# Four weight loads issued by ScalarE in heads 5 to 10 instead of by SyncE after the last row of maxima

## The chip, the cores and the metric

The kernel runs on all eight cores of one Trainium2 chip. Each core computes 128 of the 1,024 token rows of the output (two batches of 512) and exchanges nothing with the others. The metric is the device time of one execution in microseconds, which is that of the slowest core.

## The reference

One decoder layer in float32 on x of 2 x 512 x 128. It adds three parts to the residual:

```python
x = x + attn(layernorm(x), Wq, Wk, Wv, Wo)             # 16 heads of 64, 4 key heads, rotary and ALiBi
x = x + xattn(layernorm(x), ctx, mask, W_q, W_k, W_v, W_o, b_o)   # 8 heads, 32 context rows
x = x + ffn(layernorm(x), ...)

def ffn(x, ...):
    x = x + msa(ln(x, ln1_w, ln1_b), w_qkv, w_proj)     # 16 heads of 8
    x = x + moe(ln(x, ln2_w, ln2_b), gate_w, gate_b, w1, w2)   # 8 experts, the best one by argmax
    return x
```

The layer norms subtract the mean and divide by the root of the variance plus 1e-5. msa needs all 512 rows of its batch, and so do the keys and values of the first attention; the experts are only needed for the core's own 128 rows.

## The kernel before

Every core holds the 512 rows of its batch in SBUF as four tiles of 128 (xres), its own tile first. The stages follow each other: the first attention over all 512 rows and 16 heads, the cross attention, the keys and values and the 16 small heads of msa, then the gate and the experts for the first tile.

Each engine has a queue written out by hand. For the first attention all engines walk the same list, PLAN, and take what is theirs. Its entries are ("proj", "swap", "cos", "sin", "add", "hi", "lo") for the making of the q and k operands of ten jobs, ("sq", n, t) for a score matmul of head n (TensorE L533) whose row maximum VectorE takes (L924), ("m", n) for carrying the 512 maxima of head n into a row of the operand, ("st", n, t) for the transposed scores of head n and key tile t (TensorE L564, L565) and their exp on ScalarE (L1204, into probs), ("sum", n) for adding the exps on GpSimd (L1319), and ("pv", "den", "rc", "norm", "wo", "res") for the output of a pair of heads. "sq" runs about one head ahead of "st".

The score banks alternate, so score matmul number k waits for exp number k - 2 (semaphore a_exp). Score (n, 0) also waits for the row of maxima of head n (a_mdma) and for the q operands of its pair (a_q).

SyncE issues all DMAs. At the start: the inputs and the first weights. Along PLAN: the q operands of a job, copied from SBUF to SBUF as six DMAs of 128 KB (L412, L420); the row of maxima of each head from 1 on (L399); rows of positions; and, one in each head from 6 on, nine small later loads (L439). After the whole of PLAN come w1 in two halves, w2 and w_msa (L444, L447, L449), then the output.

After PLAN, ScalarE waits for w2 (e_w2), copies it rounded into w2hi (L1222, four copies), and goes on with the cross attention, where its first work is the copy of the transposed layer norm (L1228). GpSimd waits for all ten later loads by one semaphore:

```python
pool.wait_ge(s_later, N_LATER)                                  # N_LATER = 16 * 10; w_msa counts as one
nc.gpsimd.tensor_copy(maskf[:], mask8[:]).then_inc(x_mask, 1)   # L1331
...
nc.gpsimd.memset(qfull[:, MG:2 * MG].bitcast(F32), 0.0)...      # L1335
for f in range(2):
    pool.wait_ge(s_stat, 2 + f)
    ...
    nc.gpsimd.tensor_tensor(rstd[:, 0, both], ...pow)           # L1339
```

s_stat is raised by VectorE with vareps (L979), two tiles at a time. VectorE then waits for rstd and computes xnorm (L983), TensorE transposes it (L650), and so on. w_msa is stored where prepw was (prep_w is read by ("prep", 0) and ("prep", 1); p_done says that this is over), w1 where w_rest was (whi, wlo are made from it), w2 where the position rows auxr are (a_qaux says that they have been read). keep_warm is a helper that lets TensorE multiply ones into an idle bank.

Of the kernel before, what the change touches and what calls it, by code (L numbers as in the profile page):

```python
# [28 lines left out]
E, HID = 8, 512  # L29
# [34 lines left out]
def job_of(g, p):  # L64
    return JOBS.index(("q", g, p))
# [13 lines left out]
LATE = 2  # L79
ROWS_PE = 1  # L80
LATER_AT = 6


def attention_plan():
# [114 lines left out]
def decoder_kernel(nc, x, mask, first_w, rest_w, cos_sin, w_v, wo_att, aux_q, aux_k, prep_w, prep_ctx, bo_x, ln_cols, w_msa, w_mv, w_proj, split_cols, gate_w, gate_b, expert_id, w1, w2, out):  # L199
    ctx = ExitStack()  # L200
    with ctx:  # L201
        def sb(name, shape, dt=F32):
            return ctx.enter_context(nc.sbuf_tensor(name, shape, dt))

        def sem(name):
            return ctx.enter_context(nc.semaphore(name))
# [20 lines left out]
        w1s = warena[:].rearrange("p (e h) -> p e h", e=E)  # L227
        w2s = sb("w2s", [P, HT, E * D])
# [36 lines left out]
        wm = prepw[:].rearrange("p a h d -> p (a h d)").rearrange("p (g n c) -> p g n c", g=MG, n=2)  # L265
# [31 lines left out]
        def den_bank(p):  # L297
            return MISC[turn(("den", p))[0]] if p < PAIRS - 2 else ROWB
# [4 lines left out]
        s_later, s_wv, s_wo = sem("s_later"), sem("s_wv"), sem("s_wo")  # L303
# [4 lines left out]
        a_whi, a_wlo = sem("a_whi"), sem("a_wlo")  # L308
# [6 lines left out]
        a_qaux = [sem(f"a_qaux{s}") for s in range(2)]  # L315
# [5 lines left out]
        p_blk, p_done = sem("p_blk"), sem("p_done")  # L321
# [12 lines left out]
        e_w1, e_w2, e_w2hi, e_w2lo = (sem(f"e_{n}") for n in ("w1", "w2", "w2hi", "w2lo"))  # L334
# [38 lines left out]
        @block.sync  # L373
        def _(sp):
            xv = x.rearrange("(t p) d -> p t d", p=P)
            for half in range(2):
                sp.dma_start(xres[:, 2 * half:2 * half + 2], xv[:, 2 * half:2 * half + 2]).then_inc(s_x[half], 16)
            sp.dma_start(idnw[:], first_w).then_inc(s_w[0], 16)
            sp.dma_start(cossin[:], cos_sin).then_inc(s_const, 16)
            sp.dma_start(auxk[AUX:MROW + 1], aux_k).then_inc(s_aux_in, 16)  # L380
            sp.dma_start(auxq, aux_q.rearrange("s r h l -> (s r) h l")).then_inc(s_aux_in, 16)
            sp.dma_start(w_rest, rest_w).then_inc(s_w[1], 16)
            sp.dma_start(wvs[:], w_v).then_inc(s_wv, 16)
            sp.dma_start(prepc[:], prep_ctx).then_inc(s_prep, 16)
            sp.dma_start(prepw[:], prep_w).then_inc(s_prep, 16)

            def position_rows(g):
                s = g % 2
                if g >= 2:
                    sp.wait_ge(a_st, QT * G * (g - 1))  # L390
                else:
                    sp.wait_ge(s_zero, 1)
                    sp.wait_ge(s_auxr, 1)
                sp.dma_start(qaux[AUX:AUX + 4, G * s:G * s + G].bitcast(F32), auxr[4 * g:4 * g + 4]).then_inc(a_qaux[s], 16)

            def maximum_row(n):

                sp.wait_ge(a_mx, QT * n + QT)
                sp.dma_start(qaux[MROW:MROW + 1, n % SLOTS].bitcast(F32).rearrange("o (q t) -> o q t", t=QT),  # L399
                             mneg[:, n % 2].bitcast(F32)).then_inc(a_mdma[n % 2], 16)  # L400

            def high_operands(i):

                g, p = JOBS[i][1:]
                if g >= 2:
                    sp.wait_ge(a_st, QT * (G * (g - 2) + 2 * p + 2))
                sp.wait_ge(a_hi, i + 1)
                for dst in (qaux, qfull):
                    for j in range(2):
                        half, u = slice(HD * j, HD * j + HD), G * (g % 2) + 2 * p + j  # L410
                        if (i, j) != (0, 0) or dst is qfull:
                            sp.dma_start(dst[0:HD, u].bitcast(F32), qhi[half, i % 2].bitcast(F32)).then_inc(a_qh[i] if dst is qaux else a_q[i], 16)  # L412

            def low_operands(i):

                g, p = JOBS[i][1:]
                sp.wait_ge(a_lo[i], 1)
                for j in range(2):
                    half, u = slice(HD * j, HD * j + HD), G * (g % 2) + 2 * p + j
                    sp.dma_start(qfull[HD:P, u].bitcast(F32), qlo[half, i % 2].bitcast(F32)).then_inc(a_q[i], 16)  # L420

            position_rows(0)
            position_rows(1)
            later = [(lncols, ln_cols), (wproj, w_proj), (splitc, split_cols), (gatew, gate_w), (wmv, w_mv)]
            later += [(dst, src.partition_broadcast(P)) for dst, src in ((box, bo_x), (gateb, gate_b), (eid, expert_id), (mask8, mask))]
            for e in PLAN:
                if e[0] == "hi" and JOBS[e[1]][0] == "q":
                    high_operands(e[1])
                elif e[0] == "lo" and JOBS[e[1]][0] == "q":
                    low_operands(e[1])  # L430
                    if e[1] == job_of(1, 0):
                        sp.dma_start(wos[:], wo_att).then_inc(s_wo, 16)
                elif e[0] == "m" and e[1] >= ROWS_PE:
                    maximum_row(e[1])
                elif e in (("st", G - 1, QT - 1), ("st", 2 * G - 1, QT - 1)):
                    position_rows(e[1] // G + 2)
                elif e[0] == "st" and e[2] == 1 and LATER_AT <= e[1] < LATER_AT + len(later):
                    dst, src = later[e[1] - LATER_AT]
                    sp.dma_start(dst[:], src).then_inc(s_later, 16)  # L439
            sp.wait_ge(a_whi, 2)  # L440
            sp.wait_ge(a_wlo, 2)
            for c in range(2):
                half = slice(c * E // 2, (c + 1) * E // 2)
                sp.dma_start(w1s[:, half], w1.rearrange("e d h -> d e h")[:, half]).then_inc(e_w1, 16)  # L444
            sp.wait_ge(a_qaux[0], 32)
            sp.wait_ge(a_qaux[1], 32)
            sp.dma_start(w2s[:], w2).then_inc(e_w2, 16)  # L447
            sp.wait_ge(p_done, 2)
            sp.dma_start(wm, w_msa).then_inc(s_later, 16)  # L449

            sp.wait_ge(e_acc, 1)
            sp.dma_start(out, acc[:, 0]).then_inc(s_out, 16)
            sp.wait_ge(s_out, 16)
# [671 lines left out]
        def _(act):  # L1125
# [20 lines left out]
            def attention(e):  # L1146
# [62 lines left out]
                elif kind == "denout":  # L1209
# [3 lines left out]
                        act.wait_ge(a_rc, QT * p)  # L1213
                    nc.scalar.copy(dsb[:], den_bank(p)[:]).then_inc(a_dens, 1)  # L1214

            for e in PLAN:
                attention(e)


            act.wait_ge(e_w2, 16)  # L1220
# [231 lines left out]
```

## Time and profile before

| what | value |
|---|---|
| median of 3 runs | 214.82 us (214.15 to 215.7) |
| the profiled execution | 214.62 us |
| its spans on the eight cores | 205.2 to 212.8 us, core 7 the longest |
| TensorE matmul busy | 192.8 us (91%) |
| VectorE busy | 150.0 us (70%) |
| ScalarE busy | 108.6 us (51%) |
| GpSimd busy | 104.5 us (49%) |
| mean DMA rate | 70 GB/s |

The span goes from the first to the last instruction of a core; the time of the execution has what lies around it as well. The rows and the page are those of core 7. Times in the timelines are from the start of that core's own span. A row of the timeline merges instructions of one line that follow each other (x2 is two of them) and gives start, length, engine and line, and in brackets how long the engine sat idle before it and for whom. SPq is the DMA queue of SyncE: the row is the time that an issue took, not the transfer.

### The profile page before, as it was taken

What the parts mean: (1) busy time and instruction counts of PE and PEld (TensorE: products, weight loads), DVE (VectorE), ACT (ScalarE), POOL (GpSimd) and SP (SyncE); (2) the same over time, 40 slices, a digit from 0 to 9 for tenths busy, and PEclk for the clock granted to TensorE, in tenths of its full rate; (3) what the DMA queues carried; (4) which work ended last, traced back from release to release, by engine and by line L of the source; (5) the groups of instructions that cost most, each with busy time, mean ns of one, the idle gap of its engine ahead of it and who ended that gap; (6) DMA issues with size and microseconds to landing.
All of it is one profiled execution on the core that took longest, in us unless ns stands there. A gap on an engine that the chain in (4) does not pass through costs nothing. (4 is left out here: it accounts for less than half of the span.)

```text
span 212.8 us, 3379 instructions; the slowest of 8 cores (205.2 to 212.8 us)
## 1 busy us (share of the span) xinstructions
PE 192.8 (91%) x1233; PEld 127.5 (60%) x1233; DVE 150.0 (70%) x272; ACT 108.6 (51%) x193; POOL 104.5 (49%) x86
## 2 busy tenths in 40 slices
PE   8489989999999899999999999927998899987994
PEld 8367767645466445564564554815995544466994
DVE  1468859887899979899989786625867886126324
ACT  2358896778875676655345443071223376750020
POOL 7233566579468875857875746066012890001000
PEclk9758999999999999999999999995799999999999
DMA  5983264651006431504200079800000000000000
GB/s 110 230 217 73 53 148 100 154 129 25 0 5 146 100 70 26 125 5 106 65 1 1 1 224 346 313 11 3 0 0 3 0 0 3 0 3 0 0 5 12
DMA packets 10349, 14.97 MB, mean 70 GB/s; under 512 B 4091, under 2 KB 5243, under 8 KB 10172
## 3 DMA queue, kind: packets, MB, share of 16 engines
q1 hardware_dynamic: 10332, 14.75, 27.9%
q8 instruction: 10, 0.16, 0.3%
q14 instruction: 7, 0.06, 0.1%
HBM read 8.36 MB, written 0.07 MB: 40 GB/s over the span
## 5 line engine op out<-in xcount | busy, mean ns | idle before, releaser
L1204 ACT ACTIVATE probs<-bank 128x512 f32<-128x512 f32 x64 | 37.5, 600 | 28.4 <-PE bank L565 27.7
L1319 POOL TENSOR_TENSOR psums<-psums,probs 128x512 f32<-128x512 f32 x32 | 44.9, 1405 | 8.9 <-ACT probs L1204 7.0
L924 DVE TENSOR_REDUCE mneg<-bank 128x1 fp32r<-128x512 f32 x64 | 42.0, 672 | 10.2 <-PE bank L533 9.6
L533 PE MATMUL bank<-khaux,qaux 96*128 96x512 f32 x64 | 29.1, 463 | 2.4 <-DVE mneg L924 1.0
L572 PE MATMUL bank<-probs,vst 128*64 128x512 f32 x128 | 30.8, 604 | 0.0
L564 PE MATMUL bank<-qaux,khaux 97*128 97x512 f32 x64 | 28.6, 446 | 0.5 <-ACT probs L1204 0.5
L626 PE MATMUL bank<-onesb 128*128 128x128 bf16 x360 | 26.6, 234 | 1.2 <-DVE onesb L834 1.1
L1319 POOL TENSOR_TENSOR psums<-probs 128x512 f32<-128x512 f32 x16 | 20.4, 1276 | 12.1 <-ACT probs L1204 12.1
L626 PEld LDWEIGHTS bank<-onesb 128*128 128x128 bf16 x360 | 24.1, 107 | 3.4 <-DVE onesb L834 1.1
L565 PE MATMUL bank<-qfull,klohi 128*128 128x512 f32 x64 | 25.5, 399 | 0.0
L533 PEld LDWEIGHTS bank<-khaux,qaux 96*128 96x128 f32 x64 | 19.6, 309 | 9.8 <-DVE mneg L924 5.6
L564 PEld LDWEIGHTS bank<-qaux,khaux 97*128 97x128 f32 x64 | 12.1, 190 | 18.1 <-issue 13.2
L936 DVE RECIPROCAL rden<-dsb 128x128 f32<-128x128 f32 x24 | 22.1, 932 | 0.9 <-ACT dsb L1214 0.9
L1167 ACT COPY rope_s<-bank 32x512 f32<-32x512 f32 x32 | 18.5, 577 | 3.6 <-PE bank L508 3.2
L572 PEld LDWEIGHTS bank<-probs,vst 128*64 128x64 f32 x128 | 7.8, 136 | 13.8 <-issue 10.4
L1310 POOL TENSOR_TENSOR qlo<-qk,qhi 128x512 fp32r<-128x512 f32 x7 | 8.9, 1278 | 11.7 <-ACT qhi L1183 11.7
L1049 DVE TENSOR_REDUCE mmax<-bank 128x1 fp32r<-128x512 f32 x16 | 10.9, 689 | 3.2 <-PE bank L709 3.1
L565 PEld LDWEIGHTS bank<-qfull,klohi 128*128 128x128 f32 x64 | 12.2, 190 | 1.4
L1268 ACT ACTIVATE probs<-bank 128x512 f32<-128x512 f32 x16 | 9.5, 595 | 3.3 <-PE bank L726 3.2
L709 PE MATMUL bank<-qfull 128*128 128x512 f32 x16 | 8.2, 521 | 1.2 <-DVE mmax L1049 1.2
L1359 POOL TENSOR_TENSOR rstd<-vareps,minus_half 128x1 f32<-128x1 f32 x1 | 0.6, 553 | 16.8 <-DVE vareps L1073 16.8
L915 DVE TENSOR_TENSOR qk<-rope_c,rope_s 128x512 f32<-128x512 f32 x10 | 8.5, 852 | 0.1
(194 smaller groups left out, 311.8 us busy)
## 6 DMA issues: line engine op xcount, KB each, us to landing
qfull<-qhi SPq DMA_DIRECT2D x16, 128.0 KB, 2.4
qfull<-qlo SPq DMA_DIRECT2D x16, 128.0 KB, 2.4
warena<-in_w SPq DMA_DIRECT2D x2, 1024.0 KB, 10.0
w2s<-in_w SPq DMA_DIRECT2D x1, 2048.0 KB, 18.2
qaux<-qhi SPq DMA_DIRECT2D x15, 128.0 KB, 2.3
cossin<-in_cos_sin SPq DMA_DIRECT2D x1, 512.0 KB, 7.3
warena<-in_rest_w SPq DMA_DIRECT2D x1, 512.0 KB, 9.4
prepw<-in_prep_w SPq DMA_DIRECT2D x1, 512.0 KB, 11.2
```

The costliest lines, as they stand in the source:

```text
L533: nc.tensor.matmul(MAXB[t % 2][:], qaux[0:MROW, u].rearrange("k (q t) -> k t q", t=QT)[:, t], khaux[0:MROW, g], start=True, stop=True).the ...
L564: nc.tensor.matmul(STB[t % 2][:], khaux[0:MROW + 1, g, keys], qaux[0:MROW + 1, u], start=True, stop=False)
L565: nc.tensor.matmul(STB[t % 2][:], klohi[:, g, keys], qfull[:, u], start=False, stop=True).then_inc(a_st, 1)
L572: ins = nc.tensor.matmul(OUTB[HD * j:HD * j + HD, :], vst[:, t, p // 2], probs[:, (2 * p + j) % 4, t], start=(t == 0), stop=(t == QT - 1))
L626: nc.tensor.matmul(idle[:, 0:P], onesb[:], onesb[:], start=True, stop=True)
L924: nc.vector.tensor_reduce(mneg[:, n % 2, t:t + 1], MAXB[t % 2][:], AX.X, ALU.max, negate=True).then_inc(a_mx, 1)
L936: nc.vector.reciprocal(rden[:, cols], dsb[:, cols]).then_inc(a_rc, 1)
L1049: nc.vector.tensor_reduce(mmax[:, n:n + 1], MAXB[n % 2][:], AX.X, ALU.max, negate=True).then_inc(m_mx, 1)
L1167: ins = nc.scalar.copy(rope_s[dst, i % 2], mb[src, :])
L1204: nc.scalar.activation(probs[:, n % 4, t], STB[t % 2][:], ACT.Exp, scale=HD ** -0.5).then_inc(a_exp, 1)
L1268: nc.scalar.activation(probs[:, i // QT, i % QT], score_bank(i // QT, i % QT)[:], ACT.Exp, scale=DK ** -0.5).then_inc(m_exp, 1)
L1319: ins = nc.gpsimd.tensor_tensor(sums, probs[:, n % 4, 0] if t == 1 else sums, probs[:, n % 4, t], ALU.add)
```

## The change

The four DMAs leave the end of SyncE's queue. ScalarE issues them on its own DMA queue, each after the third exp of a head: the halves of w1 in heads 5 and 6, w_msa in head 8, w2 in head 10. The waits that keep them from overwriting what is still read move along with them (a_whi is met by ScalarE's own order).

```diff
+WEIGHTS_AT = (5, 6, 8, 10)
...
-            sp.wait_ge(a_whi, 2)
-            sp.wait_ge(a_wlo, 2)
-            for c in range(2):
-                half = slice(c * E // 2, (c + 1) * E // 2)
-                sp.dma_start(w1s[:, half], w1.rearrange("e d h -> d e h")[:, half]).then_inc(e_w1, 16)
-            sp.wait_ge(a_qaux[0], 32)
-            sp.wait_ge(a_qaux[1], 32)
-            sp.dma_start(w2s[:], w2).then_inc(e_w2, 16)
-            sp.wait_ge(p_done, 2)
-            sp.dma_start(wm, w_msa).then_inc(s_later, 16)
...
+            def expert_weights(n):
+                if n == 0:
+                    act.wait_ge(a_wlo, 2)
+                if n < 2:
+                    half = slice(n * E // 2, (n + 1) * E // 2)
+                    act.dma_start(w1s[:, half], w1.rearrange("e d h -> d e h")[:, half]).then_inc(e_w1, 16)
+                elif n == 2:
+                    act.wait_ge(p_done, 2)
+                    act.dma_start(wm, w_msa).then_inc(s_later, 16)
+                else:
+                    for s in range(2):
+                        act.wait_ge(a_qaux[s], 32)
+                    act.dma_start(w2s[:], w2).then_inc(e_w2, 16)
+
             for e in PLAN:
                 attention(e)
+                if e[0] == "st" and e[2] == 2 and e[1] in WEIGHTS_AT:
+                    expert_weights(WEIGHTS_AT.index(e[1]))
```

## Rows read from the trace of the kernel before

**Rows 1.** Waits of core 7: engine, waiting work, releaser: us in total, times, longest

```profile
POOL maskf L1331 <- DMA prepw<-in_w_msa: 8.7, 1, 8.7
ACT qaux L1222 <- DMA w2s<-in_w: 6.5, 1, 6.5
...
PE bank L650 <- DVE xnorm L983: 4.2, 1, 4.2
```

**Rows 2.** Timeline of core 7, SyncE's queue, VectorE and GpSimd, 121 to 144 us

```profile
121.94 1.15 SPq L449 DMA_DIRECT2D prepw<-in_w_msa  x1
...
139.52 0.17 DVE L979 TENSOR_SCALAR vareps<-meanvar 128x2 f32<-128x2 f32 x1
140.29 0.21 POOL L1331 CAST maskf<-mask 128x32 f32<-128x32 uint8 x1 [8.71 <-DMA prepw<-in_w_msa]
...
142.63 1.39 POOL L1339 TENSOR_TENSOR rstd<-vareps,minus_half 128x2 f32<-128x2 f32 x2
143.38 1.28 DVE L983 TENSOR_SCALAR xnorm<-xres,meanvar,rstd 128x128 f32<-128x128 f32 x4 [3.69 <-POOL rstd L1339]
```

**Rows 3.** Spans and mean granted TensorE clock of the cores

```profile
core 0: 212.2 us, clock 0.976
...
core 4: 205.2 us, clock 0.992
...
core 6: 207.7 us, clock 0.992
core 7: 212.8 us, clock 0.959
```

**Rows 4.** Timelines of VectorE: core 4 (two rows), core 0 (two), core 6 (one)

```profile
137.24 0.17 DVE L979 TENSOR_SCALAR vareps<-meanvar 128x2 f32<-128x2 f32 x1
137.60 1.28 DVE L983 TENSOR_SCALAR xnorm<-xres,meanvar,rstd 128x128 f32<-128x128 f32 x4 [0.19 <-POOL rstd L1339]
...
139.51 0.17 DVE L979 TENSOR_SCALAR vareps<-meanvar 128x2 f32<-128x2 f32 x1
143.50 1.28 DVE L983 TENSOR_SCALAR xnorm<-xres,meanvar,rstd 128x128 f32<-128x128 f32 x4 [3.82 <-POOL rstd L1339]
...
140.14 1.28 DVE L983 TENSOR_SCALAR xnorm<-xres,meanvar,rstd 128x128 f32<-128x128 f32 x4 [0.70 <-POOL rstd L1339]
```

**Rows 5.** Stretches: engines busy, granted clock, DMA share, GB/s; core 7, last row core 4

```profile
97.00:103.00 6.00, 6.00 (x25) 2.56 (x26) 5.96 (x9) 2.41 (x5) 5.84 (x5) 1.00 0.56 127
...
130.00:135.00 5.00, 5.00 (x38) 3.49 (x36) 1.17 (x3) 0.59 (x1) 1.58 (x1) 1.00 1.10 367
...
145.00:150.00 5.00, 4.54 (x14) 3.12 (x15) 2.17 (x4) 1.00 (x2) 3.17 (x4) 0.50 0.01 3
...
140.00:145.00 5.00, 4.54 (x64) 4.09 (x63) 4.68 (x8) 1.09 (x3) 2.38 (x3) 1.00 0.01 3
```

**Rows 6.** The page's DMA issues: count, KB each, median us from issue to landing

```profile
w2s<-in_w SPq DMA_DIRECT2D x1, 2048.0 KB, 18.2
...
qaux<-mneg SPq DMA_DIRECT2D x15, 2.0 KB, 2.0
```

**Rows 7.** Timeline of core 7: issue of row 8, and the score (8,0)

```profile
74.75 0.59 SPq L399 DMA_DIRECT2D qaux<-mneg  x1
...
79.01 0.50 PE L564 MATMUL bank<-qaux,khaux 97*128 97x512 f32 x1
```

**Rows 8.** Timeline of core 7 around head 10, row 12 and score (12,0)

```profile
97.13 1.09 ACT L1204 ACTIVATE probs<-bank 128x512 f32<-128x512 f32 x2
...
99.24 2.72 SPq L420 DMA_DIRECT2D qfull<-qlo  x2
...
99.99 0.40 PE L564 MATMUL bank<-qaux,khaux 97*128 97x512 f32 x1
...
102.01 0.58 SPq L399 DMA_DIRECT2D qaux<-mneg  x1
...
105.27 0.50 PE L564 MATMUL bank<-qaux,khaux 97*128 97x512 f32 x1
```

## The prediction

> **What bounds the kernel now.** First read the spans of the eight cores [rows 3]: core 7 (212.8 us) and core 0 (212.2) end last, core 4 is at 205.2 with the same program. The time is that of the slowest core, so the question is what cores 7 and 0 have that core 4 has not. The page's stripes say that TensorE is busy almost without a gap to about 138 us, so in the attention stage the matmul stream is the bound and the order of the loads doesn't show. Then the list of waits of core 7 [rows 1] gives two waits that end with a DMA: GpSimd stood 8.7 us until w_msa had landed, ScalarE 6.5 us until w2 had. TensorE's wait of 4.2 us for xnorm is in the same place.
>
> The timeline of core 7 [rows 2] tells which of them is on the path. The last vareps of the second layer norm (DVE L979) begins at 139.52 and ends at 139.69. All that is then needed is the power on GpSimd (L1339). But GpSimd's queue stands at L1331, where it waits for the ten later loads; the last of these was issued at 121.94 and lets it go at 140.29. It does the mask and the clearing of qfull, and comes to L1339 only at 142.63. xnorm begins at 143.38. ScalarE's wait for w2 is beside this: its copy of xnT waits for the transposes of xnorm anyway. So the chain is: SyncE sends w1, w2 and w_msa only behind the last row of maxima, w_msa is the last of 4.7 MB, and everything from the layer norm on is late by it.
>
> The other cores are a natural experiment [rows 4]. On core 4 vareps ends at 137.41 and xnorm begins 0.19 us later: its loads landed in time. On core 0 vareps ends at 139.68 and xnorm waits to 143.50. On core 7 the gap is 143.38 - 139.69 = 3.69.
>
> From xnorm to the end of the span, again with [rows 3]: core 4 205.2 - 137.60 = 67.6; core 6 207.7 - 140.14 = 67.6; core 7 212.8 - 143.38 = 69.4; core 0 212.2 - 143.50 = 68.7. Core 6 was late too, but not by so much, and lost nothing after it. Core 7 lost a further 1.85 us. The stretches say where [rows 5]: from 145 to 150 core 7's granted TensorE clock was 0.50, which is the lower of its two levels (1.2 GHz), after TensorE had stood for 4.2 us [rows 1]; core 4, which did not stand, kept 1.00 in the same work.
>
> **The change part by part.** Taken out: four DMAs (two halves of w1, w2, w_msa) behind the last row of maxima on SyncE, with their waits. Nothing else is behind them on SyncE but the output. Added: the same four on ScalarE, after the third exp of heads 5, 6, 8 and 10. Both users (L1331 and L1222) are reached at about 132 us, and the last load is now issued at about 98 us.
>
> Gain, step 1: the wait at the layer norm. Without it GpSimd does the mask and the clearing right after its last sum at about 132 us, while it is idle, and L1339 follows vareps as on core 4. xnorm on core 7 then begins at 139.69 + 0.19 = 139.88 instead of 143.38: 3.50 us. Core 0: 139.87 instead of 143.50, 3.63 us. ScalarE's four copies of w2 (3.9 us) fall into its idle time from 132.5, before the first copy of xnT, which they don't hold up. What is late next is vareps itself, that is the last sums, denominators and residuals of attention, which no load touches.
>
> Gain, step 2: the clock. TensorE's gap shrinks from 4.2 us to under 1, as on core 4, so I take the tail of core 4: 67.57 us, a gain of 1.85 us on core 7 and 1.1 on core 0. Ends: 0 (the clock falls all the same) and 1.85. Core 4 and core 6 speak for the full value.
>
> New spans: core 7 139.88 + 67.57 = 207.45, core 0 139.87 + 67.57 = 207.44; the others work out at 205.2 to 206.9. So the slowest core gives back 212.8 - 207.45 = 5.35 us.
>
> Cost, step 3: ScalarE's time to issue. A DMA issue on SyncE took 0.58 (L399 at 102.01) to 1.15 us (L449, into a full queue) [rows 2, 8]; no ScalarE issue is in this trace, so these are the ends. Each delays the fourth exp of its head (in head 5 the copy of otsb too). In head 10 the exps (10,2) and (10,3) end at 97.13 + 1.09 = 98.22, and the first that needs the latter is the score matmul (11,1) at 99.99 [rows 8]: 1.77 us of cover against 0.6 to 1.15. This stands for four; the other three have 1.7, 2.4 and 2.5 us. The two waits inside (a_qaux, p_done) were met long before. I take 0. Without cover it would be 4 x 0.6 to 4 x 1.15, 2.3 to 4.6 us. ScalarE's delay can't help anything, so the lower end is 0.
>
> Cost, step 4: the other queue's transfers. The loads leave a time in which the DMA engines were needed for nothing urgent and enter one in which they carry the q operands (six DMAs of 128 KB in a job, SBUF to SBUF) and the rows of maxima, which the score matmuls wait for. A row takes 2.0 us to land [rows 6]. Row 12 is issued at 102.01 behind SyncE's two slow issues of qlo (2.72 us), lands at 104.0, and score (12,0) begins at 105.27 [rows 8]: only 1.27 us of cover. w2 will be issued at about 98, just when the six transfers of job 9 drain; from 97 to 103 the engines are at 0.56 already [rows 5]. Row 8 is issued at 74.75, lands at 76.75 and is needed at 79.01 [rows 7]: 2.26 us of cover, with the second half of w1 issued at about 71, among the transfers of job 7.
> Lower end: 0, if the drain isn't slowed. Below nothing it can't be, for no transfer on SyncE becomes shorter. Fair sharing: the drain that remains, about 98.3 to 101, takes twice as long, so SyncE and row 12 are 2.7 us later: 2.7 - 1.27 = 1.4 us of stall; row 8 stays inside its cover. Upper end: all of w2 goes first. 2.1 MB at the 367 GB/s of the stretch from 130 to 135 [rows 5] is 5.7 us: 5.7 - 1.27 = 4.4 us; for row 8, 1.05 MB, 2.9 - 2.26 = 0.6 us. Together 0 to 5.0. TensorE has no slack in this stretch, so a stall counts in full. The rows before show transfers of one queue only; I take the middle between no slowing and fair sharing, 0.7 us, as the drain already ends a microsecond before the row is issued.
>
> The Trainium skill speaks against the change here: "DMA: Bandwidth & Descriptors", section "Issuing engines are not separate DMA queues", says that DMAs started by different engines run on the same 16 engines and interleave, and that a second issuing engine only saves time on the sequencer. By that rule alone the second queue gives nothing, and the earlier time of issue gives it all; that is also how my sum is made. No trace of before has two such queues. The same page, section "Queues, rings and completion order", lets an engine drain a whole packet of one ring before it turns to the next; by that the sum would lean towards the upper end of step 4, which is rival (a).
>
> **How the numbers follow.** The profiled execution took 214.62 us, 1.82 more than its slowest span, and the median of the three runs is 214.82, 0.20 more. 207.45 + 1.82 + 0.20 = 209.47 without costs; with 0.7 of step 4, 210.2.
>
> **The rivals.** (a) The rows are late for real: w2 goes ahead of most of job 9 and row 12, stall 2 to 4.4 us, 211.5 to 213.9, say 212.7. For it: 1.27 us of cover and the long issues of qlo. Against: rows and w2 sit in different rings. (b) The clock isn't given back, as it falls on whatever gap is left: 1.85 us more, 212.0. For it: core 0 lost 1.1 us and core 7 1.85 after nearly the same wait, so the loss doesn't follow the wait alone. Against: cores 4 and 6. (c) Slower than before: in the loads of before, w2 took 18.2 us to land [rows 6], from about 120.8 to 139.0, and w_msa was there at 140.3 [rows 2]; 4.7 MB in 18.5 us are 255 GB/s, when all cores loaded at once. At that rate w2 takes 8.2 us, a half of w1 4.1. If both hold SyncE's ring back for all that time, row 12 is 8.2 - 1.27 = 6.9 late and row 8 1.8: 8.7 us, 218.2. It decides from 5.35 us of stalls on. Against it: small transfers would have to stand wholly behind another ring. (d) It doesn't do what it says: w2 or w_msa isn't what L1331 waits for. Then nothing changes, 214.8. Only w_msa landed that late, and the box, mask and others had been issued before, so 2 in 100. (e) Nothing is slowed and the early cores show a bonus: below 209.2.
>
> Chances: forecast (209.2 to 211.4) 0.60, (a) 0.16, (b) 0.08, (c) 0.04, (d) 0.02, (e) 0.10. The range takes in (a) to its middle and (b), and half of (e): 208.8 to 212.9. A measurement of this kernel tells about 1% from no change, 212.7 and 217.0 are the bounds: faster the forecast, (e), (b) and half of (a), 0.86; within 1% the rest of (a), (d) and a mild (c), 0.11; slower 0.03.
>
> **What the profile after would show.** Step 1: L1331 starts at about 132, L1339 within 0.2 us of vareps, xnorm within 0.4 of it, on all cores; no wait of ScalarE for w2. Step 2: clock 1.00 at 140 to 155 on each core, and 67.6 us from xnorm to the end. Step 3: four DMA issues on ScalarE of 0.5 to 1.2 us, the score matmuls behind them not moved. Step 4: scores (8,0) and (12,0) not over 1 us after the row of their time before; vareps on core 7 at 139.7 plus the stall. I am wrong if vareps moves by more than 1.5 us, or if the tail from xnorm stays at 69.

## The result, and the profile after

The changed kernel takes 221.44 us (median of 4 runs, 221.12 to 222.51), the kernel before 214.69 in the same runs: 1.032 times as long, 95% interval 1.029 to 1.036. Forecast were 210.2 us and 208.8 to 212.9. A run in which one half of the chip was slow is left out of every number here: of the second experiment below this leaves one run in five, of the first eight in ten, of the eighth three in four.

In the profiled execution (221.36 us) core 0 is the slowest, and a second DMA queue is there:

```profile
span 219.6 us, 3378 instructions; the slowest of 8 cores (212.4 to 219.6 us)
...
q10 hardware_dynamic: 1344, 4.72, 8.1%
```

Line numbers have moved by some lines: L555 is the score matmul, L400 the row of maxima. The waits of core 0, to be read against [rows 1], where GpSimd waited longest for w_msa:

```profile
POOL rstd L1346 <- DVE vareps L970: 5.2, 1, 5.2
...
PE bank L555 <- DMA qaux<-mneg: 7.0, 1, 7.0
...
PE bank L555 <- issue: 2.7, 1, 2.7
```

The waits for w_msa and w2 are gone, and GpSimd waits for vareps, as it should. In their place TensorE waits for a row of maxima in the midst of attention. The end of attention and the layer norm on core 0, to be read against [rows 2, 4]:

```profile
143.72 0.21 POOL L1338 CAST maskf<-mask 128x32 f32<-128x32 uint8 x1
...
151.88 0.17 DVE L970 TENSOR_SCALAR vareps<-meanvar 128x2 f32<-128x2 f32 x1
152.02 0.60 DVE L974 TENSOR_SCALAR xnorm<-xres,meanvar,rstd 128x128 f32<-128x128 f32 x2
```

xnorm follows vareps at once, and from there to the end it is 219.6 - 152.02 = 67.6 us, at a granted clock of 1.00: steps 1 and 2 came out to a tenth or two. But vareps ends at 152.05 and not at 139.68. So all of the loss lies before it. The timeline of core 0 (SPq and ACTq are the issues of SyncE and ScalarE) shows the two places. First heads 6 to 8, with the halves of w1; the issues at 66.21 and 72.68 are those of rows 7 and 8, the scores at 67.55, 73.97, 79.69 and 82.31 are (6,3), (7,0), (7,2) and (8,0):

```profile
62.28 0.45 ACTq L1212 DMA_DIRECT2D warena<-in_w  x1
...
66.21 0.60 SPq L400 DMA_DIRECT2D qaux<-mneg  x1
...
67.55 0.39 PE L555 MATMUL bank<-qaux,khaux 97*128 97x512 f32 x1
...
72.68 0.59 SPq L400 DMA_DIRECT2D qaux<-mneg  x1
...
73.97 0.47 PE L555 MATMUL bank<-qaux,khaux 97*128 97x512 f32 x1 [2.69 <-issue]
...
79.69 0.50 PE L555 MATMUL bank<-qaux,khaux 97*128 97x512 f32 x1
...
82.31 0.50 PE L555 MATMUL bank<-qaux,khaux 97*128 97x512 f32 x1
```

Then heads 10 to 12, with w2. The issue at 105.54 is that of row 12, score (12,0) is the one at 115.65:

```profile
99.60 0.35 ACTq L1219 DMA_DIRECT2D w2s<-in_w  x1
...
105.54 0.60 SPq L400 DMA_DIRECT2D qaux<-mneg  x1
...
106.75 0.39 PE L555 MATMUL bank<-qaux,khaux 97*128 97x512 f32 x1
115.65 0.76 PE L555 MATMUL bank<-qaux,khaux 97*128 97x512 f32 x1 [7.02 <-DMA qaux<-mneg]
...
119.94 0.40 PE L555 MATMUL bank<-qaux,khaux 97*128 97x512 f32 x1
```

The DMA issues of rows 7, 8 and 12, of w2 and of the first operands of job 9, with us from issue to landing in the last column, against [rows 6]:

```profile
qaux<-mneg SPq DMA_DIRECT2D x1, 2.0 KB, 7.7
...
qaux<-mneg SPq DMA_DIRECT2D x1, 2.0 KB, 8.1
...
qaux<-mneg SPq DMA_DIRECT2D x1, 2.0 KB, 9.9
...
w2s<-in_w ACTq DMA_DIRECT2D x1, 2048.0 KB, 14.0
...
qaux<-qhi SPq DMA_DIRECT2D x2, 128.0 KB, 12.2
```

Row 7 landed at 66.21 + 7.7 = 73.9, and score (7,0) started at 73.97. Row 12 landed at 105.54 + 9.9 = 115.4, and score (12,0) started at 115.65. The loads ahead of them had landed about 2 us before: the first half of w1 after 9.4 us, at 71.7, and w2 at 99.60 + 14.0 = 113.6. So a row of 2 KB landed only behind a load of 1 or 2 MB that had been issued 4 to 6 us before it. The stretches of core 0, columns as in [rows 5]:

```profile
102.00:105.00 3.00, 3.00 (x16) 1.58 (x14) 2.96 (x6) 1.19 (x2) 2.84 (x3) 1.00 1.11 279
105.00:108.00 3.00, 3.00 (x14) 1.55 (x12) 2.48 (x5) 1.28 (x3) 2.12 (x3) 1.00 0.88 290
108.00:111.00 3.00, 0.63 (x4) 0.00 (x0) 1.88 (x2) 0.29 (x1) 2.32 (x2) 1.00 1.00 251
111.00:114.00 3.00, 0.00 (x0) 0.00 (x0) 0.00 (x0) 0.00 (x0) 0.00 (x0) 0.83 0.81 148
...
116.00:121.00 5.00, 5.00 (x19) 4.37 (x19) 1.53 (x3) 1.74 (x4) 0.46 (x1) 0.62 0.00 0
```

From 102 to 114 the engines moved 3 x (279 + 290 + 251 + 148) GB/s = 2.9 MB: w2 (2.1) and job 9 (0.8), and next to nothing else. They were full until both had drained, and the row came with the rest. Behind each of the two stalls TensorE's granted clock was low for some us (0.72 on average from 74 to 80, 0.62 from 116 to 121).

The same scores of core 0 in the kernel before, (6,3), (7,0), (7,2), (8,0), (11,3), (12,0), (12,2), behind the issue of row 7:

```profile
66.17 0.55 SPq L399 DMA_DIRECT2D qaux<-mneg  x1
...
68.34 0.39 PE L564 MATMUL bank<-qaux,khaux 97*128 97x512 f32 x1
71.99 0.50 PE L564 MATMUL bank<-qaux,khaux 97*128 97x512 f32 x1
...
76.17 0.50 PE L564 MATMUL bank<-qaux,khaux 97*128 97x512 f32 x1
...
78.79 0.50 PE L564 MATMUL bank<-qaux,khaux 97*128 97x512 f32 x1
...
103.25 0.40 PE L564 MATMUL bank<-qaux,khaux 97*128 97x512 f32 x1
105.05 0.50 PE L564 MATMUL bank<-qaux,khaux 97*128 97x512 f32 x1
107.53 0.40 PE L564 MATMUL bank<-qaux,khaux 97*128 97x512 f32 x1
```

That gives the account of core 0. Each piece is how much later the changed kernel is at that point, less how much later it already was at the point before:

| piece | us |
|---|---|
| ahead at (6,3): 67.55 - 68.34 | -0.79 |
| stall at (7,0), row 7: (73.97 - 71.99) + 0.79 | +2.77 |
| lower clock to (7,2): (79.69 - 76.17) - 1.98 | +1.54 |
| nothing to (11,3): (106.75 - 103.25) - 3.52 | -0.02 |
| stall at (12,0), row 12: (115.65 - 105.05) - 3.50 | +7.10 |
| lower clock to (12,2): (119.94 - 107.53) - 10.60 | +1.81 |
| from there to vareps: 12.37 - 12.41 | -0.04 |
| from vareps to the end: 67.55 - 72.52 | -4.97 |
| sum, 219.6 - 212.2 | +7.4 |

The other cores show the same with other sizes: score (12,0) stood for row 12 on all eight, 6.3 to 7.0 us on cores 0, 3, 5 and 7 and 3.7 to 4.4 on the other four, and (7,0) stood 2.5 to 3.3 us on cores 0, 1, 3, 5 and 7. Why the cores differ isn't shown.

### The profile page after: what moved, and what is told of

Read it like the earlier page. It is cut to its first block and busy times, and to the rows that moved or that the text cites. A ratio compares the mean times of both kernels' runs of the same rounds, so it can differ in the third digit from the quotient of the medians.

```text
span 219.6 us, 3378 instructions; the slowest of 8 cores (212.4 to 219.6 us)
## 1 busy us (share of the span) xinstructions
PE 192.5 (88%) x1233; PEld 127.1 (58%) x1233; DVE 150.5 (69%) x272; ACT 108.5 (49%) x193; POOL 104.6 (48%) x86
## 5 line engine op out<-in xcount | busy, mean ns | idle before, releaser
L555 PE MATMUL bank<-qaux,khaux 97*128 97x512 f32 x64 | 29.3, 458 | 10.2 <-DMA qaux<-mneg 7.0
L524 PE MATMUL bank<-khaux,qaux 96*128 96x512 f32 x64 | 29.6, 471 | 3.0 <-DVE mneg L915 1.4
L563 PE MATMUL bank<-probs,vst 128*64 128x512 f32 x128 | 31.7, 621 | 0.0
L555 PEld LDWEIGHTS bank<-qaux,khaux 97*128 97x128 f32 x64 | 12.5, 195 | 27.9 <-issue 23.8
L617 PE MATMUL bank<-onesb 128*128 128x128 bf16 x360 | 25.6, 231 | 1.1 <-DVE onesb L825 1.1
L556 PE MATMUL bank<-qfull,klohi 128*128 128x512 f32 x64 | 26.2, 410 | 0.0
L524 PEld LDWEIGHTS bank<-khaux,qaux 96*128 96x128 f32 x64 | 19.6, 310 | 10.8 <-DVE mneg L915 5.9
L617 PEld LDWEIGHTS bank<-onesb 128*128 128x128 bf16 x360 | 23.3, 105 | 2.7 <-issue 1.4
L594 PE MATMUL bank<-wos,onorm 128*128 128x128 f32 x56 | 8.6, 301 | 0.0
## 6 DMA issues: line engine op xcount, KB each, us to landing
warena<-in_w ACTq DMA_DIRECT2D x2, 1024.0 KB, 10.6
```

The source lines that it names most:

```text
L524: nc.tensor.matmul(MAXB[t % 2][:], qaux[0:MROW, u].rearrange("k (q t) -> k t q", t=QT)[:, t], khaux[0:MROW, g], start=True, stop=True).the ...
L555: nc.tensor.matmul(STB[t % 2][:], khaux[0:MROW + 1, g, keys], qaux[0:MROW + 1, u], start=True, stop=False)
L556: nc.tensor.matmul(STB[t % 2][:], klohi[:, g, keys], qfull[:, u], start=False, stop=True).then_inc(a_st, 1)
L563: ins = nc.tensor.matmul(OUTB[HD * j:HD * j + HD, :], vst[:, t, p // 2], probs[:, (2 * p + j) % 4, t], start=(t == 0), stop=(t == QT - 1))
L617: nc.tensor.matmul(idle[:, 0:P], onesb[:], onesb[:], start=True, stop=True)
```

## The experiments

Theory A: a big load fills the DMA engines that all queues share, the small transfers issued beside or behind it land when it has, and the first of them that TensorE needs stops it. Its rivals: ScalarE's issuing costs (B), the second queue costs because it goes ahead (C), and others named where they come up. Each is compared with the kernel before in the same series, 214.1 us.

**1. w2 back to the end of SyncE's queue**

```diff
-                if e[0] == "st" and e[2] == 2 and e[1] in WEIGHTS_AT:
+                if e[0] == "st" and e[2] == 2 and e[1] in WEIGHTS_AT and WEIGHTS_AT.index(e[1]) in (0, 1, 2):
...
+            sp.dma_start(w2s[:], w2).then_inc(e_w2, 16)     # SyncE, behind the last row of maxima
```

> w1 and w_msa stay on ScalarE in heads 5, 6 and 8; w2 goes back to the end of SyncE's queue. In the changed kernel score (12,0) stood 7.1 us behind row 12 (issued at 105.54, landed 9.9 us later), while w2 (issued at 99.60) landed at 113.6, and the lower clock after it cost 1.8. Theory A (a big load holds back the small transfers that share its engines, until it has landed): row 12 lands in 2 us again, row 7 stays late. 221.4 - 7.1 - 1.8 = 212.5 us. Theory B (what costs is ScalarE's issuing, equally at each of the four places): a quarter of the loss comes back, about 218. w2 alone at the end lands by about 133, before the layer norm at 141, so it costs nothing there by either.

Measured: 213.86 us, ratio 0.999 (0.995 to 1.002). Row 12 lands in 2.0 to 2.2 us again, the stall at (12,0) is gone on all cores, and 7.6 of the 8.9 us come back; B's 218 is out. The rest of the miss is that row 7 was held longer on some cores. On the slowest, core 2, row 7 and its score were:

```profile
67.70 0.59 SPq L400 DMA_DIRECT2D qaux<-mneg  x1
...
74.80 0.47 PE L558 MATMUL bank<-qaux,khaux 97*128 97x512 f32 x1 [1.83 <-issue]
...
83.74 0.47 PE L558 MATMUL bank<-qaux,khaux 97*128 97x512 f32 x1 [2.09 <-DMA qaux<-mneg]
```

There score (8,0), at 83.74, stood for row 8 too, which it didn't on core 0 of the changed kernel.

**2. w1 back to the end of SyncE's queue.** The calls for heads 5 and 6 are left out, the loop over the two halves stands again behind the last row.

> w_msa and w2 stay on ScalarE in heads 8 and 10; both halves of w1 go back to the end of SyncE's queue, where nobody waits for them before the experts. Theory A: row 7 lands in 2 us, the stall of 2.8 us at score (7,0) and 1.5 us of lower clock go, the stall of row 12 stays: 221.4 - 4.3 = 217.1 us. Theory B (issuing): half of the loss comes back, about 215.

Measured: 218.91 us. The stall at (7,0) is gone, that of row 12 is there:

```profile
PE bank L560 <- DMA qaux<-mneg: 7.3, 1, 7.3
```

The time is 1.8 above what A gave and 3.9 above B's 215; it is one run. With the first experiment: w2 makes most of the loss, w1 the rest, each by the rows behind it.

**3. The same loads at the same places, by SyncE**

```diff
-                    act.dma_start(w2s[:], w2).then_inc(e_w2, 16)
+                    sp.dma_start(w2s[:], w2).then_inc(e_w2, 16)    # likewise the other three
```

> The same four loads at the same places in the list of heads, but issued by SyncE on its own queue. Theory A: the engines are the same, so it is no better than the changed kernel; in one ring the rows even stand wholly behind: 220 to 224 us. Theory C (the second queue is the cause, because it is served ahead of SyncE's): without a second queue the rows are late by less than 2 us in all, 210 to 213 us.

Measured: 223.43 us, ratio 1.043 (1.037 to 1.050). Row 12 and score (12,0) of its slowest core:

```profile
105.35 1.43 SPq L400 DMA_DIRECT2D qaux<-mneg  x1
...
115.56 0.76 PE L570 MATMUL bank<-qaux,khaux 97*128 97x512 f32 x1 [5.93 <-DMA qaux<-mneg]
```

The row lands 9.9 us after its issue here as there. C falls: one queue or two, it is the place in time that costs. (On this core w2 was issued at 103.63, behind the high operands of job 9, which then landed in 2.3 and 4.1 us. The row behind it was held all the same.)

**4. Only w_msa on ScalarE.** The call for head 8 alone stays; w1 and w2 follow the last row on SyncE.

> Only w_msa (512 KB) is issued by ScalarE, in head 8; w1 and then w2 stay at the end of SyncE's queue. By theory A w_msa delays a row by 1.3 us (3.3 us to land in the changed kernel), within its cover, so no score stands. GpSimd's wait at the layer norm is gone, but ScalarE still waits for w2 (landed at 139.0 on core 7 before), copies it for 3.9 us to 142.9 and only then copies xnT, which before began at 144.4; w2 may land a little sooner, as w_msa no longer shares. So about 1.5 of the 3.5 us come back, and the clock perhaps: 211.3 to 213.2 us, 212.3 the middle. If the wait for w2 didn't matter, 209.5.

Measured: 211.13 us, ratio 0.987 (0.984 to 0.991), a little better than forecast. The slowest core shows the wait that is next once GpSimd is free: the copies of w2 start when it lands and end at 142.5, and the copy of xnT starts then:

```profile
138.65 3.88 ACT L1237 CAST qaux<-w2s 128x1024 fp32r<-128x1024 f32 x4 [5.63 <-DMA w2s<-in_w]
...
142.44 0.36 ACT L1243 COPY xnT<-bank 128x256 f32<-128x256 f32 x1
```

**5. The order alone**

In outline:

```diff
-            (w1 in two halves) (w2) (w_msa)     # behind the last row of maxima, SyncE
+            (w_msa) (w2) (w1 in two halves)
```

> The kernel before with one change: the loads behind the last row of maxima keep their place on SyncE's queue, and only their order is w_msa, w2, w1 instead of w1, w2, w_msa. No transfer enters the stage in which rows are waited for. Theory A (what made the changed kernel slow is the rows held back; what made the kernel before slow is the order of its last loads): w_msa lands at about 125, w2 alone ahead of w1 took 8.2 to land in the first experiment, so about 131, copies by 136; xnorm follows vareps by 0.2 as in the changed kernel. The full gain of the forecast without its costs: 209.0 to 210.0 us on the scale where before is 214.1 to 214.7. Theory D (w1 behind them still slows w2 because all are in flight together): ScalarE waits for w2 to about 137, copies to 141: 210.5.

Measured: 208.88 us, ratio 0.977 (0.973 to 0.981), where 209.5 was the forecast without its costs. The slowest core:

```profile
119.52 0.44 SPq L441 DMA_DIRECT2D prepw<-in_w_msa  x1
120.05 0.38 SPq L444 DMA_DIRECT2D w2s<-in_w  x1
120.53 1.41 SPq L449 DMA_DIRECT2D warena<-in_w  x2
131.33 0.22 POOL L1331 CAST maskf<-mask 128x32 f32<-128x32 uint8 x1
...
132.23 3.88 ACT L1222 CAST qaux<-w2s 128x1024 fp32r<-128x1024 f32 x4
```

Neither GpSimd nor ScalarE waits for a load after attention any more; w1, the last, is first read at the experts. This beats both kernels with no new queue and nothing moved into attention.

**6. Rows 7, 8, 12 and 13 by TensorE**

```diff
-ROWS_PE = 1
+ROWS_PE = (0, 7, 8, 12, 13)     # matmul with the identity, ScalarE copies the row into the operand
```

> The changed kernel, but the rows of maxima of heads 7, 8, 12 and 13 go through TensorE and a copy of ScalarE into the operand, as row 0 always did, and not by DMA. The loads stay where they are. Theory A: the stalls at scores (7,0) and (12,0) go, as nothing that TensorE soon needs comes by DMA then (operands of a job are used two heads later). It pays 4 times some 0.4 us of matmuls: 209.5 + 1.6 = 211 us. Theory E (the loads slow the stage in other ways: the q operands, SyncE's full queue, SBUF): it stays above 216.

Measured: 217.69 us, ratio 1.016 (1.012 to 1.019): neither 211 nor the changed kernel. Score (12,0) no longer stands, but on core 7 this does:

```profile
112.11 0.81 PE L535 MATMUL bank<-khaux,qaux 96*128 96x512 f32 x1 [4.47 <-DMA qaux<-qhi]
```

It is the matmul for the maxima of head 14. It runs nearly two heads ahead of the score of its head and needs the high operands of job 9, which took up to 13.3 us to land beside w2. The expectation had taken them for harmless. In the changed kernel no matmul stood for them: the longer wait for row 12 covered theirs.

**7. Nine pieces of 512 KB on ScalarE's queue**

```diff
-WEIGHTS_AT = (5, 6, 8, 10)
+WEIGHTS_AT = (4, 7, 8, 9, 11, 12, 13, 14, 15)     # w1, w1, w_msa, w1, w1, w2 x4
```

> ScalarE's own queue as in the changed kernel, but the loads in nine pieces of 512 KB, one after the third exp of heads 4, 7, 8, 9 (w1, w_msa, w1, w1), 11 (w1) and 12 to 15 (w2); none in heads 5, 6 and 10, in which the q operands are sent and the cover of the next row is least. Theory A: one piece delays a row by 1.3 us, as w_msa did (3.3 us to land), less than the cover of 2.3 to 4 us; no score stands: 209.3 to 210.5 us. If any load on a second queue costs, 212 and more.

Measured: 209.5 us, ratio 0.978 (0.976 to 0.980). A piece of w1 or w2 landed in about 4 us, no row took over 4.5, and no score stood for one:

```profile
w2s<-in_w ACTq DMA_DIRECT2D x4, 512.0 KB, 4.2
```

So the second queue and ScalarE's issuing are harmless in themselves. (In the text of the expectation the pieces are listed by head; the four of w1 are those of heads 4, 7, 9 and 11.)

**8. w_msa behind row 5 on SyncE, w2 and w1 at the end.** As the fifth, with w_msa moved up.

> No ScalarE queue: SyncE sends w_msa right behind the row of maxima of head 5, in a stretch with no q operands, and at the end w2 and then w1. Theory A: the same as with the order alone, 209.0 to 210.0 us, at best 0.3 less because w2 lands a little sooner.

Measured: 208.92 us, ratio 0.977 (0.973 to 0.981), the same as the fifth.

**9. and 10. w2 as eight DMAs with rows of 2 KB, from HBM and from SBUF**

```diff
-                    act.dma_start(w2s[:], w2).then_inc(e_w2, 16)
+                    for c in range(HT):
+                        for k in range(2):
+                            cols = slice(k * E * D // 2, (k + 1) * E * D // 2)
+                            act.dma_start(w2s[:, c, cols], w2[:, c, cols]).then_inc(e_w2, 16)
```

(In the tenth the source is wos[:, cols]; w2 isn't loaded, so that kernel's output is another.)

> The changed kernel, but w2 leaves as eight DMAs of 256 KB one behind the other in head 10, each with rows of 2 KB, as the q operands have, instead of one DMA with rows of 16 KB. Same bytes, same place. Theory F (an engine serves the two queues in turn, one packet each, so the 16 KB packets of w2 took eight times the share of the 2 KB packets of the q operands, which then took 9.3 to 12.2 us): the q operands of job 9 and row 12 land in 5 to 6 us, the stall at (12,0) falls from 7.1 to 2 or less: 215 to 216 us. Theory G (bytes ahead count, whatever their packets): no change, 220 to 222 us. With half of w1, in 2 KB rows already, small transfers took 8 us, which speaks for G.

> As the one before, but the eight DMAs read SBUF (the tile of the output weights, eight times) and not HBM, so w2 isn't loaded and the output is another. Theory H (the eight cores together ask more of the HBM than it gives, and packets that wait for it hold the engines): with no HBM the q operands and row 12 land in 4 us or less, the stall at (12,0) is 1 us or less: 214 to 215.5 us. Theory G (bytes on the engines count): SBUF to SBUF the engines moved about 215 GB/s at a full share, 2.1 MB are 10 us, so the stall is as long as before or longer: 220 to 223 us.

Measured: 219.22 us, ratio 1.025 (1.019 to 1.032), and 221.29 us, ratio 1.033 (1.024 to 1.041). The times can't decide, as both made a new cost: the issues in a row kept ScalarE's next exps back. In the tenth:

```profile
101.78 7.17 ACTq L1224 DMA_DIRECT2D w2s<-wos  x6
...
108.99 1.09 ACT L1195 ACTIVATE probs<-bank 128x512 f32<-128x512 f32 x2 [6.97 <-issue]
```

What can be read are the DMA engines. The stretch from 105 to 108 of the slowest core, the ninth and then the tenth:

```profile
105.00:108.00 3.00, 3.00 (x9) 0.67 (x8) 1.55 (x2) 0.60 (x1) 1.39 (x2) 0.65 1.06 253
```

```profile
105.00:108.00 3.00, 0.00 (x0) 0.00 (x0) 1.02 (x2) 0.00 (x0) 0.00 (x0) 1.00 1.05 260
```

Full at about 255 GB/s with HBM and without, so the engines move no more when the HBM isn't read; that speaks against H. As to F and G, the high operands of job 9 landed in 8.9 to 12.2 us beside rows of 16 KB (median of the two on each core), 5.3 to 8.4 beside rows of 2 KB and 3.4 to 3.7 in the tenth. Row 12, which decides, landed in 7.8 to 9.9 us in the changed kernel and in 8.6 to 10.6 in the ninth, and not in the 5 to 6 of F. The tenth had it in 4.9 to 5.5 us, but there the pieces left over 8 us and the row was issued when most of them had gone. So beside the smaller rows the operands landed sooner and the row of maxima didn't, and what makes an engine serve one transfer before another isn't settled.

**11. Whole loads in heads without operands**

```diff
-WEIGHTS_AT = (5, 6, 8, 10)
+WEIGHTS_AT = (7, 9, 8, 13)
```

> The changed kernel with its four whole loads on ScalarE's queue moved to heads without q operands: halves of w1 in heads 7 and 9, w_msa in 8, w2 in 13. Theory A: row 9 (cover 3.3 us) and row 11 (3.4 us) are held for some 5 us by a half of w1, 1 to 2 us of stall each; row 15 has 5.2 us of cover and w2 has landed by about 124: no stall. 210 to 213 us. If the size of a load alone decided, and not the place, the time would stay near 221.

Measured: 215.48 us, ratio 1.006 (1.003 to 1.010). This is above the 210 to 213 of A and 6 below the changed kernel: the place counts, but the whole w2 doesn't fit even here. Rows 9 and 11, which A had stand 1 to 2 us each behind a half of w1, landed in 2.5 to 5.8 us, and no score stood 1 us for them. What cost was row 15, on four cores. On the slowest w2 landed in 10.8 us, row 15 in 7.8, and score (15,0) came with it, followed by 6 us at a mean clock of 0.58:

```profile
118.42 0.47 SPq L400 DMA_DIRECT2D qaux<-mneg  x1
...
126.33 0.77 PE L555 MATMUL bank<-qaux,khaux 97*128 97x512 f32 x1 [3.86 <-issue]
```

I had expected w2 to land by 124; it was 126.

**12. w2 in head 13, rows 7, 8 and 15 by TensorE.** ROWS_PE = (0, 7, 8, 15) and WEIGHTS_AT = (5, 6, 8, 13).

> In the sixth experiment score (12,0) no longer stood, but the score matmul of head 14 that takes the maxima (L535) stood 4.5 us for the high part of the q operands of job 9, issued beside w2 and landed in up to 13 us: the wait had moved from one small transfer to the next. Here w2 is issued in head 13, after the operands of job 9, and the rows of heads 7, 8 and 15 go through TensorE. Theory A (every small transfer behind a big load is late, and the first that TensorE needs sets the time): no operand and no row is beside w2, only the operands of jobs 6 and 7 beside w1, which are needed two heads later: 209.5 + 3 x 0.5 = 211 us, at most 213 if the q operands of job 7 are late too. Theory E (the loads slow the stage in other ways): 215 us and more, as e6.

Measured: 210.82 us, ratio 0.984 (0.980 to 0.988). With no row beside a big load, w1 in heads 5 and 6 and w2 in head 13 cost little more than the three rows' matmuls: on cores 3, 5 and 7 a matmul for the maxima stood 0.6 to 0.8 us for its high operands, issued beside the second half of w1. The 215 and more of theory E is out: what the loads cost the stage, they cost through the transfers that TensorE waits for.

## Why the prediction was wrong

**What bounds the kernel, and steps 1 and 2** held. On core 0 xnorm began 0.14 us behind the start of vareps, the clock stayed at 1.00 from there on, 67.6 us to the end, and where the loads cost nothing the kernel takes 208.9 to 209.5 us (fifth, seventh and eighth experiments), against the 209.47 of the sum. Rival (b) is out with this, and rival (d) too.

**Step 3** held: ScalarE's issues took 0.35 to 0.45 us, less than the 0.58 taken as the lower end, and the scores behind the issues at 62.28 and 99.60 kept their distance to those of the kernel before.

**Step 4 failed.** I wrote "the middle between no slowing and fair sharing, 0.7 us"; on core 0 it was 2.8 + 7.1 = 9.9 us of stalls and 1.5 + 1.8 = 3.3 us of lower clock behind them, 13.2 in all, where the upper end was 5.0. It is the mechanism of rival (c), small transfers held back until the load has landed, to which I gave 4 in 100, and even its 218.2 was short. Three things made the term so small, and a fourth would have:

- The stated reason, "the drain already ends a microsecond before the row is issued", supposed that the drain would still end there. It ended at 114. The sum to make was all bytes in flight: 2.9 MB of w2 and job 9 at the rate of the stage, some 250 GB/s, not 2.1 MB at the 367 GB/s [rows 5] of a stretch in which nothing else was moved.
- Row 7 was left out. It was issued 4 us behind the first half of w1 and took 7.7 us to land, more than the 71.99 - 66.17 = 5.8 us between its issue and its score in the kernel before. I had priced row 8 alone, as its cover was less. It landed at 72.68 + 8.1 = 80.8, behind the 78.79 at which the kernel before needs it; it cost core 0 nothing only because the stall for row 7 had moved its score to 82.31.
- The lower clock was counted as a gain at the layer norm and not as a price of new stalls: 3.3 us.
- The operands of job 9 got no price of their own, only the row behind them. In the changed kernel this didn't show, but the sixth experiment has a matmul for the maxima stand 4.5 us for them.

The against of rivals (a) and (c), that rows and w2 sit in different rings, was no reason: the third experiment puts them in one ring, and row 12 takes 9.9 us again. The section "Issuing engines are not separate DMA queues" of "DMA: Bandwidth & Descriptors" in the Trainium skill says that DMAs run on the same 16 engines and interleave whichever engine started them; the traces agree, with 9.9 us for the row by one queue and by two. I had quoted it and then held the second queue for a shelter in the chances.

**What was asked too late.** The gain needed w_msa and w2 sooner, not w1. That w1, the first of the three in the queue, is the one that nobody waits for until the experts could be read from the kernel before. Its place behind the others gives the whole gain (208.88 us in the fifth experiment), and no cost of it shows.

## What to carry to other kernels

Before moving a load earlier, list every small transfer issued from then until it has landed, on any queue. Let each land only when all bytes in flight have moved at the rate of the full engines, and compare that with its cover, the time until its user needs it; here this is a bound from above, as the rows beside a half of w1 in the eleventh experiment landed sooner. Count a stall of TensorE with the lower clock behind it. And first look whether the order within the late queue gives the gain for nothing.

## What the runs showed of the hardware

- A DMA of 2 KB that lands in 2.0 to 2.2 us with no load beside it (row 12 of the first experiment) took 5.4 to 10.7 us beside a load of 1 or 2 MB and the operands of a job, from another queue or from its own. Without operands it took 4.6 to 7.9 us beside 2 MB and 2.5 to 5.8 beside 1 MB, and beside the 512 KB of w_msa no more than 5.3.
- Full engines moved about 250 to 290 GB/s of mixed transfers, with HBM as the source or without.
- A DMA issue on ScalarE took 0.35 to 0.45 us and went ahead of work that stands before it in the program: the one placed after the exp (6,2) was issued at 68.28, that exp began at 69.17 or later. With eight issues in a row (tenth experiment) ScalarE was held for 8.3 us, and its next exp came 7 us late.
